# Three steps of a blockwise quantiser from VectorE to GpSimd, in a kernel of convolution, state-space mixing and a quantised linear layer

## The chip, the cores and the metric

One core of a Trainium2 chip runs the whole program. Its engines are TensorE (PE; PEld is its weight load), VectorE (DVE), ScalarE (ACT), GpSimd (POOL) and SyncE (SP), which issues the transfers. The metric is the device time of one execution in microseconds (us); less is better.

## The reference, cut to what matters

The input is u, 2 sequences of 4096 tokens with 256 channels. Two residual layers follow each other: a state-space mixer, and a linear layer on blockwise quantised activations.

```python
x = u + mixer(layernorm(u))          # projections, 4-tap convolution, chunked scan, gate, W_out
x = x + einsum('bsd,od->bso', quant(layernorm(x)), quant_w) + bias

# quant, for each block of 32 channels of a token:
amax  = max(abs(xb)); e = floor(log2(amax)); scale = exp2(e - 2) * exp2(0.5 * tanh(4 * delta))
xs    = xb / scale
q     = sign(xs) * fp4_round(clip(abs(xs), 0, 6))   # rounds to steps of 0.5, 1 or 2
y     = scale * q
```

In the kernel the activation's common factor exp2(0.5 * tanh(4 * delta)) is folded into the weights, so what is left of `scale` behind the rounding is a power of two for each block of 32.

## The kernel before, in words

The 8192 tokens are 16 **blocks** of 512. A block is worked on in 18 **slots** (`SLOTS`), written out engine by engine in a fixed order: 16 slots for the 16 pairs of heads, slot 10 (`"X"`) for the x channels and slot 14 (`"Z"`) for the gate channels of the next block. Every engine has a function `body(b, p, ...)` with a loop over the slots `v`; the order of its instructions is the order in the program, and engines wait for each other by counters (`Steps`: one semaphore for each engine and kind of work, counted up by each named step).

The work of a slot, for a pair of heads, has two tiles, b and c. For each, PE projects (L1335), ACT makes the last tap with the bias (L1045) and the third tap (L1053, into TAP), VectorE adds the first tap (L505) and the second (L508), and POOL adds the two halves (`add_taps`, L867). These are called the b taps and the c taps, and POOL's the b add and the c add. One slot later PE transposes the b tile ("tokens", L1318, needs the b add), multiplies the scores (L1389, need the c add), the states (L1367) and the decays (L1378); ACT takes the exponential (LM, L1063); VectorE does the scan (L516), the carry (L521) and the masked product MM (L527), and PE the outputs (L1405, L1410).

Between them lies the work of other blocks. In slots 15 (`a_weighted`, the product for XW, L883) and 16 (`a_gate`, L914) POOL prepares the next block. VectorE's small product DM (L573) stands in slot 5. The second layer of a finished block is done in two halves of 256 tokens, a 128x512 tile each:

- POOL (slots 5 to 9) puts the mixer's output together (`c_step`, its last step the gate, L933); PE multiplies it with W_out; VectorE adds the residual (`c_res`) and takes the statistics (slots 10 to 12); POOL makes the root (`c_root`); ACT normalises into QX (`c_norm`, slot 13 for half 0, slot 16 for half 1).
- VectorE quantises QX in place. `c_exponents` (slots 13 and 16): the block maxima and four 128x16 steps on QE (L606 to L611). `c_scale`: the product with the inverse scale and the common factor (L635) and the clip (L615). `round_bits` (L618), `round_clamp` (L622), `round_up` (L625), `round_down` (L628). `c_quantised`: the product with the step, into XQ as bfloat16 (L646).
- Half 0 does scale, clip, bits, clamp and both roundings in slot 14 and the product in slot 15. Half 1 does scale and clip in slot 0 of the next block, bits and clamp in slot 1, the roundings in slots 2 and 3, the product in slot 5.
- PE transposes XQ (L1318, slot 16 for half 0, slot 6 for half 1), ACT copies, PE multiplies with the quantised weights (L1472), VectorE adds to the residual (`c_out`, L651, slot 17 and slot 8), SP stores.

Block 0 runs with no second layer, block 1 with half 0 alone; for blocks 2 to 15 there are both. After the last block the remaining halves run one behind the other, with nothing beside them.

Of the kernel before, what the change touches and what calls it, by code (L numbers as in the profile page):

```python
# [5 lines left out]
ALU = mybir.AluOpType  # L6
# [4 lines left out]
P = 128  # L11
# [12 lines left out]
QB = 32  # L24
# [42 lines left out]
def build(nc, u, w_in, conv_w, conv_b, z_bias, d_skip, w_out, f_w, f_b, f_dw, f_da, constf, constb, out):  # L67
# [8 lines left out]
    with ExitStack() as ctx:  # L76
# [3 lines left out]
        def sem(name):  # L80
# [135 lines left out]
        c_dve = Steps(sem("c_dve"), "res0 stats0 aggr0 res1 stats1 aggr1 amax0 floor0 expo0 inv0 step0 xs0 clip0 "  # L216
                                    "bits0 clamp0 up0 q0 xq0 amax1 floor1 expo1 inv1 step1 "
                                    "out0 xs1 clip1 bits1 clamp1 up1 q1 xq1 out1", lead=1)
# [211 lines left out]
        def _(dve):  # L430
# [199 lines left out]
            def c_exponents(b, i):  # L630
                dve.wait_ge(n_act.sem, n_act.after(f"norm{i}", b))
                exponents(c_then(b), str(i), QX[:, :])

            def c_scale(b, i):
                c_then(b)(v_.scalar_tensor_tensor(split(QX[:, :]), split(QX[:, :]), FS[:, 2, 2 * NQB:2 * NQB + 1],  # L635
                                                  q_inv.unsqueeze(2).broadcast_to([P, 2 * NQB, QB]),
                                                  ALU.mult, ALU.mult), f"xs{i}")
                clipped(c_then(b), str(i))

            def c_quantised(b, i):  # L640
                dve.wait_ge(c_dve.sem, c_dve.after(f"q{i}", b))
                if i:
                    dve.wait_ge(c_pe.sem, c_pe.after("xqt0", b))
                else:
                    dve.wait_ge(c_pe.sem, c_pe.after("xqt1", b - 1))
                v_.tensor_tensor(split(XQ[:, :]), split(QX[:, :]),  # L646
                                 q_step.unsqueeze(2).broadcast_to([P, 2 * NQB, QB]), ALU.mult).then_inc(c_dve.sem, 1)
# [51 lines left out]
            def body(b, p, a=True, c=True, tail=True, ln=True):  # L699
                g0 = b * NP  # L700
                for v in range(SLOTS):
# [28 lines left out]
                    if v == 14 and c:  # L730
                        c_scale(b - 1, 0)
                        round_bits(c_then(b - 1), "0")
                        round_clamp(c_then(b - 1), "0")
                    if v == 15 and c:
                        c_quantised(b - 1, 0)
# [9 lines left out]
                    if v == 0 and tail:  # L745
                        c_scale(b - 2, 1)
                    if v == 1 and a:
                        a_halo(b + 1, 1 - p)
                    if v == 1 and tail:
                        round_bits(c_then(b - 2), "1")  # L750
                        round_clamp(c_then(b - 2), "1")
# [8 lines left out]
                    if v == 5 and tail:  # L760
                        c_quantised(b - 2, 1)
# [61 lines left out]
            c_scale(NBLK - 2, 1)  # L823
            round_bits(c_then(NBLK - 2), "1")
            round_clamp(c_then(NBLK - 2), "1")
            round_up(c_then(NBLK - 2), "1")
            round_down(c_then(NBLK - 2), "1")
            c_quantised(NBLK - 2, 1)
# [9 lines left out]
            c_scale(t, 0)  # L838
            round_bits(c_then(t), "0")
            round_clamp(c_then(t), "0")  # L840
            round_up(c_then(t), "0")
            round_down(c_then(t), "0")
            c_quantised(t, 0)
            c_exponents(t, 1)
            c_out(t, 0)
            c_scale(t, 1)
            round_bits(c_then(t), "1")
            round_clamp(c_then(t), "1")
            round_up(c_then(t), "1")
            round_down(c_then(t), "1")  # L850
            c_quantised(t, 1)
# [3 lines left out]
        def _(pool):  # L855
# [3 lines left out]
            for steps in (a_pool, h_pool, c_pool):  # L859
                pool.sem_inc(steps.sem, steps.turns(0))  # L860
# [74 lines left out]

            def c_root(b, i):
# [7 lines left out]
            def body(b, p, a=True, c=True, tail=True, ln=True):  # L944
                for v in range(SLOTS):
# [780 lines left out]
```

## Time and profile before

| | |
|---|---|
| time, median of 3 runs | 2019.55 us (2018.31 to 2021.78) |
| the profiled execution: time, span | 2019.89 us, 2018.1 us |
| TensorE's clock, mean granted share | 0.967 |
| transfers | 92.99 MB, 46 GB/s in the mean |

[...] Times in the rows are us from the span's start. A steady block is shown, the one whose slot 0 begins near 918 us. In the rows `out<-in` names the tiles written and read, and a bracket gives the idle time of the engine ahead of the instruction and what ended it.

### The profile page before, as it was taken

Reading aid. Unit: us, or ns where it says so; the run is one execution under the profiler, and the core shown is the slowest. Engines: PE = TensorE matmul, PEld = TensorE weight load, DVE = VectorE, ACT = ScalarE, POOL = GpSimd, SP = SyncE. Lnnn points to the kernel's source line nnn. Section 1 sums busy time; section 2 is a strip of 40 time slices with the busy share of each in tenths; the row PEclk is TensorE's granted clock in tenths of the full one; section 3 lists DMA queues with packets and bytes.
Section 4 is the critical chain, followed back from the end, with each engine's and each line's share of the span. In section 5 each row is a group of like instructions: output and inputs, shape, how many; then the busy total and the mean of one; then the engine's idle time right before and its main releaser. Section 6 shows DMA issues by size and latency. Waiting matters only on the chain.

```text
span 2018.1 us, 83276 instructions
## 1 busy us (share of the span) xinstructions
PE 1695.6 (84%) x36194; PEld 1341.8 (66%) x36194; DVE 1552.2 (77%) x2854; ACT 1340.3 (66%) x2382; POOL 1112.4 (55%) x998
## 2 busy tenths in 40 slices
PE   2398898989889898989989898898989898898973
PEld 1276776767777676767767676777767677776751
DVE  4477778778787877879787887878787797878673
ACT  3566777677776767776676767667676767766540
POOL 1134475655657465665747566565746556574632
PEclk9599999999999999999999999999999999999985
DMA  4100110202021120202112020202102020211102
GB/s 95 55 26 20 45 46 22 81 16 81 23 74 29 31 71 16 81 21 76 26 46 58 21 76 21 77 24 73 29 23 79 16 81 23 65 27 42 49 15 63
DMA packets 174053, 92.99 MB, mean 46 GB/s; under 512 B 78585, under 2 KB 169466, under 8 KB 173690
## 3 DMA queue, kind: packets, MB, share of 16 engines
q1 hardware_dynamic: 173690, 87.66, 15.6%
q8 instruction: 288, 4.72, 1.0%
q14 instruction: 75, 0.61, 0.1%
HBM read 51.43 MB, written 36.18 MB: 43 GB/s over the span
## 4 chain that ended last, share of the span: by engine, by line
DVE 37%; PE 26%; ACT 17%; POOL 9%; issue 9%; SPq 2%; DMA 1%; DVEq 0%; ACTq 0%; POOLq 0%
PE ps L1335 12%; DVE TAP L508 7%; DVE BC L505 7%; DVE MM L527 5%; POOL BC L867 5%; ACT TAP L1053 4%; ACT BC L1045 4%; PE ps L1318 3%; ACT LM L1063 2%; PE ps L1389 2%; PE ps L1455 2%; DVE SCR L516 2%; PE ps L1405 2%; DVE QM L622 1%; PE ps L1472 1%
## 5 line engine op out<-in xcount | busy, mean ns | idle before, releaser
L867 POOL TENSOR_TENSOR BC<-BC,TAP 128x512 f32<-128x512 f32 x512 | 682.9, 1334 | 705.9 <-DVE TAP L508 702.8
L1335 PE MATMUL ps<-UT,WALL 128*128 128x260 f16 x6912 | 870.6, 276 | 88.2 <-DVE TAP L508 86.1
L1335 PEld LDWEIGHTS ps<-UT,WALL 128*128 128x128 f16 x6912 | 640.1, 98 | 231.6 <-DVE TAP L508 115.6
L1045 ACT ACTIVATE BC<-ps,PAR 128x512 f32<-128x512 f32 x512 | 397.8, 777 | 443.9 <-PE ps L1335 440.9
L505 DVE SCALAR_TENSOR_TENSOR BC<-ps,PAR,BC 128x512 f32<-128x512 f32 x512 | 381.4, 745 | 105.0 <-ACT TAP L1053 101.3
L508 DVE SCALAR_TENSOR_TENSOR TAP<-ps,PAR,TAP 128x512 f32<-128x512 f32 x544 | 403.5, 742 | 0.0
L1053 ACT ACTIVATE TAP<-ps,PAR 128x512 f32<-128x512 f32 x544 | 369.3, 679 | 0.2 <-POOL BC L867 0.2
L516 DVE TENSOR_TENSOR_SCAN SCR<-D,ps 128x144 f32<-128x144 f32 x256 | 115.1, 450 | 152.9 <-PE ps L1367 151.6
L527 DVE TENSOR_TENSOR MM<-ps,LM 128x512 f32<-128x512 f32 x256 | 176.1, 688 | 65.6 <-ACT LM L1063 65.4
L1389 PE MATMUL ps<-BC 64*64 64x64 f32 x8192 | 178.4, 224 | 49.3 <-POOL BC L867 37.3
L1389 PEld LDWEIGHTS ps<-BC 64*64 64x64 f32 x8192 | 143.8, 134 | 110.2 <-POOL BC L867 94.1
L1063 ACT ACTIVATE LM<-ps 128x512 f32<-128x512 f32 x256 | 153.1, 598 | 31.7 <-PE ps L1378 31.2
L1318 PE MATMUL ps<-CF,BC 128*128 128x128 f32 x1024 | 161.2, 280 | 14.6 <-ACT LM L1063 8.3
L1058 ACT ACTIVATE BTK<-ps 128x512 f32<-128x512 f32 x256 | 152.3, 595 | 4.3 <-PE ps L1318 2.4
L1405 PE MATMUL ps<-BC,SCR 128*16 128x64 f32 x4096 | 112.0, 227 | 35.1 <-DVE MM L527 34.6
L1318 PEld LDWEIGHTS ps<-CF,BC 128*128 128x128 f32 x1024 | 115.3, 142 | 38.1 <-POOL BC L867 16.7
L1405 PEld LDWEIGHTS ps<-BC,SCR 128*16 128x16 f32 x4096 | 71.3, 112 | 83.1 <-issue 82.8
L1367 PE MATMUL ps<-XW,BTK 128*32 128x32 f32 x8192 | 118.0, 199 | 0.3 <-issue 0.3
L1378 PE MATMUL ps<-RM,RS 73*64 73x128 bf16 x2048 | 106.5, 225 | 0.7 <-issue 0.7
L1410 PE MATMUL ps<-MM,XD 128*32 128x64 f32 x4096 | 106.9, 221 | 0.0
L1069 ACT ACTIVATE YSB<-ps 128x192 f32<-128x192 f32 x256 | 86.1, 336 | 28.3 <-PE ps L1410 21.9
L1367 PEld LDWEIGHTS ps<-XW,BTK 128*32 128x32 f32 x8192 | 89.3, 112 | 17.8 <-issue 0.4
(143 smaller groups left out, 1931.6 us busy)
## 6 DMA issues: line engine op xcount, KB each, us to landing
yo_d<-YSB SPq DMA_DIRECT2D x256, 64.0 KB
LNU<-in_L_attn_u SPq DMA_DIRECT2D x16, 512.0 KB, 6.4
yd_d<-YSB SPq DMA_DIRECT2D x256, 32.0 KB
EU<-ecs_d SPq DMA_DIRECT2D x32, 256.0 KB
YDO<-yo_d SPq DMA_DIRECT2D x128, 64.0 KB
YDO<-yd_d SPq DMA_DIRECT2D x32, 256.0 KB
EU<-in_L_attn_u SPq DMA_DIRECT2D x16, 512.0 KB, 5.5
out<-XRB SPq DMA_DIRECT2D x32, 256.0 KB, 2.3
```

The costliest lines, as they stand in the source:

```text
L505: v_.scalar_tensor_tensor(halves(dst), tap(src, 0), par[:, 0:1], halves(dst), ALU.mult, ALU.add).then_inc(f_dve.sem, 1)
L508: v_.scalar_tensor_tensor(t, tap(src, 1), par[:, 1:2], t, ALU.mult, ALU.add).then_inc(f_dve.sem, 1)
L527: v_.tensor_tensor(halves(MM[:, :]), psS, halves(LM[:, :]), ALU.mult).then_inc(m_dve.sem, 1)
L867: g_.tensor_tensor(dst, dst, TAP[tile][:, :], ALU.add).then_inc(f_pool.sem, 1)
L1045: a_.activation(halves(dst), tap(src, 3), ACT.Identity, bias=par[:, 4:5], scale=par[:, 3:4]).then_inc(f_act.sem, 1)
L1053: a_.activation(halves(TAP[tile][:, :]), tap(src, 2), ACT.Copy, scale=par[:, 2:3]).then_inc(f_act.sem, 1)
L1063: a_.activation(LM[:, :], psT, ACT.Exp).then_inc(b_act.sem, 1)
L1318: return nc.tensor.transpose(dst, src, (ident if idt is None else idt))
L1335: i = mm(dst, w[:, k, wp, :], utp[:, k, up, cols], start=n == 0, stop=n == KT * len(PARTS) - 1, skip_group_check=quadrant)
L1367: i = mm(psN3[jn * 32:(jn + 1) * 32, :, 1 + 2 * sub:3 + 2 * sub], BTK[:, sub, jn * 32:(jn + 1) * 32], XW[:, sub, base:base + 32].rearrange ...
L1389: i = mm(psS[half * Q:(half + 1) * Q, h, sub * Q:(sub + 1) * Q], BC[e][h * NS:(h + 1) * NS, 0, t:t + Q], BC[e][h * NS:(h + 1) * NS, 1, t:t ...
L1405: mm(psY[sub * 32:sub * 32 + 16, Q + half * Q:2 * Q + half * Q], SCR[:, j, :, 2 * sub + half], BC[e][:, 1, t:t + Q], start=True, stop=True)
```

## The change

On POOL, three new functions work on QX: `q_scale` (the product with the inverse scale), `q_clip`, and `q_times` (the product with the step, into XQ). VectorE loses `c_scale` and `c_quantised`. Because POOL's product has two tensor inputs and no third factor, VectorE multiplies the common factor into the 128x16 inverse scale at the end of `c_exponents` ("fac"). A new function on VectorE, `c_binade`, waits for POOL's clip and then does the bits and the clamp.

| step | before | after |
|---|---|---|
| half 0: scale, clip | VectorE, slot 14, ahead of the scan | POOL, slot 14, behind the "fac" of slot 13 |
| half 0: bits, clamp | VectorE, slot 14, ahead of the scan | VectorE, slot 14, behind scan, carry and masked product |
| half 0: product into XQ | VectorE, slot 15, between b and c taps | POOL, slot 15, between b and c add |
| half 1: scale | VectorE, slot 0 | POOL, slot 17 of the block before, between b and c add |
| half 1: clip | VectorE, slot 0, behind the c taps | POOL, slot 0, between b and c add |
| half 1: bits, clamp | VectorE, slot 1 | the same |
| half 1: product into XQ | VectorE, slot 5, behind DM | POOL, slot 5, between b and c add |
| XW for the next block | POOL, slot 15, between b and c add | POOL, slot 15, behind the c add |

Those who waited for VectorE's XQ (PE's transposes, ACT's `c_norm`) now wait for a counter of POOL (`q_pool`).

```diff
@@ VectorE @@
             def c_exponents(b, i):
                 dve.wait_ge(n_act.sem, n_act.after(f"norm{i}", b))
                 exponents(c_then(b), str(i), QX[:, :])
-            def c_scale(b, i):
-                c_then(b)(v_.scalar_tensor_tensor(split(QX[:, :]), split(QX[:, :]), FS[:, 2, 2 * NQB:2 * NQB + 1],
-                                                  q_inv.unsqueeze(2).broadcast_to([P, 2 * NQB, QB]),
-                                                  ALU.mult, ALU.mult), f"xs{i}")
-                clipped(c_then(b), str(i))
-            def c_quantised(b, i):
...
-                v_.tensor_tensor(split(XQ[:, :]), split(QX[:, :]),
-                                 q_step.unsqueeze(2).broadcast_to([P, 2 * NQB, QB]), ALU.mult).then_inc(c_dve.sem, 1)
+                v_.tensor_scalar(q_inv, q_inv, FS[:, 2, 2 * NQB:2 * NQB + 1], None, ALU.mult).then_inc(c_dve.sem, 1)
+            def c_binade(b, i):
+                dve.wait_ge(q_pool.sem, q_pool.after(f"clip{i}", b))
+                round_bits(c_then(b), str(i))
+                round_clamp(c_then(b), str(i))
@@ VectorE, body, ahead of the scan @@
-                    if v == 14 and c:
-                        c_scale(b - 1, 0)
-                        round_bits(c_then(b - 1), "0")
-                        round_clamp(c_then(b - 1), "0")
-                    if v == 15 and c:
-                        c_quantised(b - 1, 0)
@@ VectorE, body, behind the c taps @@
-                    if v == 0 and tail:
-                        c_scale(b - 2, 1)
                     if v == 1 and tail:
-                        round_bits(c_then(b - 2), "1")
-                        round_clamp(c_then(b - 2), "1")
+                        c_binade(b - 2, 1)
...
-                    if v == 5 and tail:
-                        c_quantised(b - 2, 1)
...
                     if v == 14 and c:
+                        c_binade(b - 1, 0)
                         round_up(c_then(b - 1), "0")
                         round_down(c_then(b - 1), "0")
@@ POOL @@
+            def q_scale(b, i):
+                pool.wait_ge(c_dve.sem, c_dve.after(f"fac{i}", b))
+                g_.tensor_tensor(QX[:, :].rearrange("p (n q) -> p n q", q=QB), QX[:, :].rearrange("p (n q) -> p n q", q=QB),
+                                 QE[:, 1, :].unsqueeze(2).broadcast_to([P, 2 * NQB, QB]), ALU.mult
+                                 ).then_inc(q_pool.sem, 1)
+            def q_clip(b, i):
+                pool.wait_ge(q_pool.sem, q_pool.after(f"xs{i}", b))
+                g_.tensor_scalar(QX[:, :], QX[:, :], 6.0, -6.0, ALU.min, ALU.max).then_inc(q_pool.sem, 1)
+            def q_times(b, i):
+                pool.wait_ge(c_dve.sem, c_dve.after(f"q{i}", b))
+                if i:
+                    pool.wait_ge(c_pe.sem, c_pe.after("xqt0", b))
+                else:
+                    pool.wait_ge(c_pe.sem, c_pe.after("xqt1", b - 1))
+                g_.tensor_tensor(XQ[:, :].rearrange("p (n q) -> p n q", q=QB), QX[:, :].rearrange("p (n q) -> p n q", q=QB),
+                                 QE[:, 2, :].unsqueeze(2).broadcast_to([P, 2 * NQB, QB]), ALU.mult
+                                 ).then_inc(q_pool.sem, 1)
@@ POOL, body, between the b add and the c add @@
-                    if v == 15 and a:
-                        pool.wait_ge(f_pool.sem, f_pool.after("b", tv))
-                        a_weighted(b + 1, 1 - p)
+                    if v == 0 and tail:
+                        q_clip(b - 2, 1)
+                    if v == 5 and tail:
+                        q_times(b - 2, 1)
+                    if v == 14 and c:
+                        q_scale(b - 1, 0)
+                        q_clip(b - 1, 0)
+                    if v == 15 and c:
+                        q_times(b - 1, 0)
+                    if v == 17 and c:
+                        q_scale(b - 1, 1)
@@ POOL, body, behind the c add @@
+                    if v == 15 and a:
+                        pool.wait_ge(f_pool.sem, f_pool.after("c", tv))
+                        a_weighted(b + 1, 1 - p)
@@ POOL, behind the last block @@
+            q_clip(NBLK - 2, 1)
+            q_times(NBLK - 2, 1)
...
+            for i in range(2):
+                q_scale(NBLK - 1, i)
+                q_clip(NBLK - 1, i)
+                q_times(NBLK - 1, i)
@@ ACT, c_norm, and PE, c_transpose: the same for each wait @@
-                pe.wait_ge(c_dve.sem, c_dve.after(f"xq{i}", b))
+                pe.wait_ge(q_pool.sem, q_pool.after(f"xq{i}", b))
```

## Rows read from the trace of the kernel before

**Rows 1.** The page's first part: busy us, share of the span, instructions.
```profile
PE 1695.6 (84%) x36194; PEld 1341.8 (66%) x36194; DVE 1552.2 (77%) x2854; ACT 1340.3 (66%) x2382; POOL 1112.4 (55%) x998
```

**Rows 2.** Timeline of POOL, slot 15: start us, us, operation; idle before, releaser.
```profile
553.77 2.23 POOL L883 TENSOR_TENSOR XW<-XD,WDT 64x512 f32<-64x512 f32 x2
```

**Rows 3.** Chain of waits in a steady block: start us, us, what.
```profile
925.01 1.39 DVE QX L615
...
981.39 1.24 POOL YDO L933
...
1012.56 0.69 DVE MM L527
```

**Rows 4.** Groups by line: busy us, mean ns of one; idle before, releaser.
```profile
L867 POOL TENSOR_TENSOR BC<-BC,TAP 128x512 f32<-128x512 f32 x512 | 682.9, 1334 | 705.9 <-DVE TAP L508 702.8
...
L907 POOL TENSOR_SCALAR XC<-XC,DSK 128x512 f32<-128x512 f32 x32 | 50.5, 1578 | 0.0
...
L615 DVE TENSOR_SCALAR QX<-QX 128x512 f32<-128x512 f32 x33 | 27.3, 829 | 1.1
L646 DVE TENSOR_TENSOR XQ<-QX,QE 128x512 bf16<-128x512 f32 x32 | 25.2, 787 | 0.3
L635 DVE SCALAR_TENSOR_TENSOR QX<-QX,FS,QE 128x512 f32<-128x512 f32 x32 | 23.9, 746 | 0.6
```

**Rows 5.** Timeline of slots 0 and 1 of the same steady block.
```profile
922.92 0.74 DVE L505 SCALAR_TENSOR_TENSOR BC<-ps,PAR,BC 128x512 f32<-128x512 f32 x1
...
923.79 0.68 ACT L1053 ACTIVATE TAP<-ps,PAR 128x512 f32<-128x512 f32 x1
...
924.40 1.71 POOL L867 TENSOR_TENSOR BC<-BC,TAP 128x512 f32<-128x512 f32 x1 [3.56 <-DVE TAP L508]
...
927.63 0.60 ACT L1063 ACTIVATE LM<-ps 128x512 f32<-128x512 f32 x1 [0.23 <-PE ps L1378]
...
929.58 0.74 DVE L505 SCALAR_TENSOR_TENSOR BC<-ps,PAR,BC 128x512 f32<-128x512 f32 x1
```

**Rows 6.** Timeline of VectorE, slots 0 and 1 of block 1.
```profile
231.20 0.74 DVE L505 SCALAR_TENSOR_TENSOR BC<-ps,PAR,BC 128x512 f32<-128x512 f32 x1
...
237.29 0.74 DVE L505 SCALAR_TENSOR_TENSOR BC<-ps,PAR,BC 128x512 f32<-128x512 f32 x1
```

**Rows 7.** Timeline of POOL and VectorE in slot 5 of the steady block.
```profile
953.44 1.27 POOL L867 TENSOR_TENSOR BC<-BC,TAP 128x512 f32<-128x512 f32 x1 [2.40 <-DVE TAP L508]
...
955.83 0.28 DVE L573 TENSOR_TENSOR DM<-AB,MK 128x128 f32<-128x128 f32 x1
955.99 1.85 POOL L867 TENSOR_TENSOR BC<-BC,TAP 128x512 f32<-128x512 f32 x1 [1.28 <-DVE TAP L508]
```

**Rows 8.** Timeline of slots 14 to 17 of the steady block.
```profile
1009.53 0.17 DVE L611 TENSOR_SCALAR QE<-QE 128x16 int32<-128x16 int32 x1
...
1014.60 0.75 DVE L505 SCALAR_TENSOR_TENSOR BC<-ps,PAR,BC 128x512 f32<-128x512 f32 x1
...
1016.09 1.66 POOL L867 TENSOR_TENSOR BC<-BC,TAP 128x512 f32<-128x512 f32 x1 [7.04 <-DVE TAP L508]
...
1017.82 2.23 POOL L883 TENSOR_TENSOR XW<-XD,WDT 64x512 f32<-64x512 f32 x2
...
1018.29 0.39 PE L1318 MATMUL ps<-IDB,XQ 128*128 128x128 bf16 x4
...
1021.74 1.28 POOL L867 TENSOR_TENSOR BC<-BC,TAP 128x512 f32<-128x512 f32 x1 [0.34 <-DVE TAP L508]
...
1024.15 0.60 PE L1318 MATMUL ps<-CF,BC 128*128 128x128 f32 x4
```

**Rows 9.** Timeline of the end, PE and VectorE.
```profile
1963.06 0.59 PE L1318 MATMUL ps<-IDB,XQ 128*128 128x128 bf16 x4 [5.86 <-DVE XQ L646]
...
1995.85 0.43 DVE L618 TENSOR_SCALAR QM<-QX 128x512 int32<-128x512 int32 x1
...
1998.28 0.69 DVE L646 TENSOR_TENSOR XQ<-QX,QE 128x512 bf16<-128x512 f32 x1
```

More of the change, by code:

```diff
@@ L215, in build @@
         y_act = Steps(sem("y_act"), "ysb", lead=2)
-        c_dve = Steps(sem("c_dve"), "res0 stats0 aggr0 res1 stats1 aggr1 amax0 floor0 expo0 inv0 step0 xs0 clip0 "
-                                    "bits0 clamp0 up0 q0 xq0 amax1 floor1 expo1 inv1 step1 "
-                                    "out0 xs1 clip1 bits1 clamp1 up1 q1 xq1 out1", lead=1)
+        c_dve = Steps(sem("c_dve"), "res0 stats0 aggr0 res1 stats1 aggr1 amax0 floor0 expo0 inv0 step0 fac0 "
+                                    "bits0 clamp0 up0 q0 amax1 floor1 expo1 inv1 step1 fac1 "
+                                    "out0 bits1 clamp1 up1 q1 out1", lead=1)
+        q_pool = Steps(sem("q_pool"), "xs0 clip0 xq0 xs1 clip1 xq1", lead=1)
         c_act = Steps(sem("c_act"), "xqt0 xqt1", lead=1)
@@ L632, in c_exponents @@
                 exponents(c_then(b), str(i), QX[:, :])
-            def c_scale(b, i):
-                c_then(b)(v_.scalar_tensor_tensor(split(QX[:, :]), split(QX[:, :]), FS[:, 2, 2 * NQB:2 * NQB + 1],
-                                                  q_inv.unsqueeze(2).broadcast_to([P, 2 * NQB, QB]),
-                                                  ALU.mult, ALU.mult), f"xs{i}")
-                clipped(c_then(b), str(i))
-            def c_quantised(b, i):
[L641 to L645, printed above, removed]
-                v_.tensor_tensor(split(XQ[:, :]), split(QX[:, :]),
-                                 q_step.unsqueeze(2).broadcast_to([P, 2 * NQB, QB]), ALU.mult).then_inc(c_dve.sem, 1)
+                v_.tensor_scalar(q_inv, q_inv, FS[:, 2, 2 * NQB:2 * NQB + 1], None, ALU.mult).then_inc(c_dve.sem, 1)
[3 more added lines that the diff above has]
+                round_clamp(c_then(b), str(i))
             def c_out(b, i):
@@ L822, in _ @@
             masked(NG - 1)
-            c_scale(NBLK - 2, 1)
-            round_bits(c_then(NBLK - 2), "1")
-            round_clamp(c_then(NBLK - 2), "1")
+            c_binade(NBLK - 2, 1)
             round_up(c_then(NBLK - 2), "1")
             round_down(c_then(NBLK - 2), "1")
-            c_quantised(NBLK - 2, 1)
             c_out(NBLK - 2, 1)
@@ L837, in _ @@
             c_exponents(t, 0)
-            c_scale(t, 0)
-            round_bits(c_then(t), "0")
-            round_clamp(c_then(t), "0")
+            c_binade(t, 0)
             round_up(c_then(t), "0")
             round_down(c_then(t), "0")
-            c_quantised(t, 0)
             c_exponents(t, 1)
             c_out(t, 0)
-            c_scale(t, 1)
-            round_bits(c_then(t), "1")
-            round_clamp(c_then(t), "1")
+            c_binade(t, 1)
             round_up(c_then(t), "1")
             round_down(c_then(t), "1")
-            c_quantised(t, 1)
             c_out(t, 1)
@@ L858, in _ @@
             g_.memset(POW[:], -0.5).then_inc(zeroed, 1)
-            for steps in (a_pool, h_pool, c_pool):
+            for steps in (a_pool, h_pool, c_pool, q_pool):
                 pool.sem_inc(steps.sem, steps.turns(0))
@@ L1079, in c_norm @@
                 if i:
-                    act.wait_ge(c_dve.sem, c_dve.after("xq0", b))
+                    act.wait_ge(q_pool.sem, q_pool.after("xq0", b))
                 else:
-                    act.wait_ge(c_dve.sem, c_dve.after("xq1", b - 1))
+                    act.wait_ge(q_pool.sem, q_pool.after("xq1", b - 1))
                 act.wait_ge(c_pool.sem, c_pool.after(f"shift{i}", b))
```

## The prediction

> **What bounds the kernel now.** I read the page's busy shares first: PE is busy 84% of the 2018.1 us span, DVE 77%, ACT 66%, POOL 55% [rows 1]. No engine is full, so the pace is set by waits that go round between engines, and a shorter instruction is worth something only where it is the last thing waited for. Then the timeline of POOL: the product for XW in slot 15 comes at 553.77 and, four blocks later, at 1017.82 [rows 2, 8], so a block takes 464.05 / 4 = 116.0 us. The kernel is sixteen nearly equal blocks, and the question is what one block gains. Third, the chain of waits inside one block. The quantiser's clip stands on it (925.01, 1.39 us), so in slots 0 and 1 VectorE is what everybody waits for; around 981 POOL's gate is on it; at 1012.56 VectorE's masked product is [rows 3]. Last, the timeline of the four places where the change puts something.
>
> **Prices.** On VectorE the removed steps last 0.75 (scale), 0.83 (clip, mean) and 0.79 us (product) [rows 4]. The clip's mean hides two states: the bits step, of the same form, takes 0.43 where POOL idles [rows 9], but the clip of slot 0 takes 1.39 [rows 3], because POOL's add runs from 924.40, and that add lasts 1.71 instead of its mean 1.33 [rows 4, 5]. The two engines hold each other up. On POOL I price the scale and the last product at the plain 128x512 two-input product or sum, 1.27 to 1.33 [rows 4, 7]. No row shows a POOL clip with two operations and constants. The nearest is POOL's one-operation multiplication by a column, 1.58 [rows 4]; below I set the add's 1.27, above two such passes, 3.16. I take 1.58, the same form of instruction with one operation fewer. For a step from one engine to the next I add 0.1 us, and 0.04 between two VectorE steps (estimates, from the distance of the end of one row and the start of the next).
>
> **Slots 0 and 1, half 1 of the older block (14 blocks).** Scale and clip leave VectorE between its c taps of slot 0 and its b taps of slot 1. ACT's input for those b taps is ready at 923.79 + 0.68 = 924.5 [rows 5], and the clip ended at 926.4, so 1.9 us come free; but the next waits take part of it back. POOL's add loses the clip's hold and ends at 925.7 instead of 926.1, the score matmuls and decays follow, and ACT's LM (927.63, 0.60) can come at most the 0.23 earlier that ACT idled ahead of it: it ends at 928.0, the masked product follows at 928.1 and the c taps 0.6 behind, at 928.7 instead of 929.58 [rows 5]: 0.9 gained. Block 1 has no quantiser work here and is a second measure: from c taps to c taps 237.29 - 231.20 = 6.09 us [rows 6] against 929.58 - 922.92 = 6.66 [rows 5]: 0.57. I take 0.75, the middle, and keep 0.57 and 0.9. POOL's own scale (slot 17) and clip (slot 0) lie between its b and c adds; in slot 0 POOL idles 3.56 ahead of its c add [rows 5], so a clip of 1.58, even of 3.16, is covered there; were it not, the score matmuls of slot 1 would wait for the rest. Bits and clamp stay in slot 1 and cost what they cost.
>
> **Slot 5, the product of half 1 (14 blocks).** POOL's b add ends at 953.44 + 1.27 = 954.71 and its c add starts at 955.99 [rows 7]: a gap of 1.28, in which the new product (1.27 to 1.33) just fits; if it were not covered, the c add would be late by what sticks out. The c add lasts 1.85 there, because VectorE's DM and XQ products hold it; DM (955.83, 0.28) remains, XQ goes. With XQ gone the add ends up to 0.57 sooner, and 0.22 if DM now waits for the new product and then holds the add. I take 0.3. The Trainium skill, "SBUF — State Buffer", section "Who interferes with whom", says that a VectorE instruction with two SBUF inputs contends with a GpSimd instruction that reads SBUF, and that the later one blocks fully. The 1.85 us add agrees. By that rule DM is held by the new product and the lower 0.22 holds: the sum below would be 8.9 us instead of 10.0.
>
> **Slots 14 to 17, half 0 and the scale of half 1 (15 blocks).** Before, VectorE works without a gap from the last exponent step (ends 1009.70) to the b taps of slot 15 at 1014.60. After: the extra 128x16 product costs 0.18 (as the 0.17 row) to 1009.9; POOL, which idles 7.04 us here, scales from 1010.0 to 1011.3 and clips to 1013.0; meanwhile VectorE does scan, carry and masked product, the latter at about 1011.3 instead of 1012.56. Bits to rounding take 1998.28 - 1995.85 = 2.43 [rows 9], from 1013.1 to 1015.5. So the b taps of slot 15 are late by 0.9, and PE's next projection behind them. POOL's b add starts 1.49 after the taps, at 1017.0; without XQ on VectorE it lasts 1.27 instead of 1.66 and ends at 1018.3 (17.75 before). The product follows to 1019.6, and PE, whose transposes of XQ stand ahead of its c projection in slot 16, starts them at 1019.7 instead of 1018.29: 1.4 late. In return the c add no longer stands behind XW: 1019.6 to 1020.9, against 1020.05 at the earliest before. XW then holds POOL to 1023.2, so the b add of slot 16 starts there and not at 1021.74, ends at 1024.5, and PE's next token transposes, 1024.15 before, come at 1024.6 [rows 8]. PE's lateness of 1.4 is absorbed in the wait for the c add, which before cost it about as much. The 1.3 us by which the masked product is early helps ACT in the same slots. What is left: 0.4 late on PE, 0.2 for the extra product behind the exponents of slot 16, less what ACT gains: I take 0.2 lost per block. With a clip at 1.27 all of this comes 0.3 sooner, 0.1 gained; with one at 3.16 it is 1.6 later, 1.8 lost. The scale in slot 17 lies between POOL's two adds.
>
> **The end.** Half 1 of block 14: scale and clip are done early, PE gets XQ at 1962.4 instead of 1963.06 [rows 9]: 0.65 gained. The two halves of the last block run alone, with nothing to hide behind: scale 0.75 -> 1.3, clip 0.43 -> 1.58, product 0.69 -> 1.3, and hops. Half 0 becomes 2.7 later; half 1 starts its scale without waiting for half 0's output, and the end is 2.4 later. Together 1.7 lost.
>
> **Sum.** 14 x (0.75 + 0.3) = 14.7 gained, 15 x 0.2 = 3.0 lost, 1.7 lost: 10.0 us gained, 0.5%. The profiled execution took 2019.89 us (span 2018.1, 1.8 around it), 0.34 over the median 2019.55: 2019.9 - 10.0 = 2010.
>
> **Rivals.** (1) *POOL's clip is dear; slower.* In slot 14 VectorE waits for it, and each us more is lost in 15 blocks and twice at the end: 17 us per us. At 3.16 the time is 2010 + 17 x 1.58 = 2037. It decides from 1.58 + 10.0 / 17 = 2.2 us on. For it: POOL's one-input multiplication (1.58) is already dearer than its two-input sum (1.33). Against: nothing else runs on POOL there. The Trainium skill, "GPSIMD Engine Reference", section "Performance versus the Vector engine", calls GpSimd the wrong engine for plain elementwise work, about twice as slow; 1.33 against 0.79 here agrees. 0.2, and 0.1 for a clip between 2.0 and 2.4, no change. (2) *The gain of slots 1 and 5 is given back later in the block*, where the chain goes over POOL (981.39 [rows 3]) and PE: then only the losses stay, 4.7 us, 2024.6. Against: these waits start from what moved, not from a clock, and the transfers are not waited for in a block. 0.1. (3) *The early masked product counts in full.* ACT is on the chain in slots 15 and 16; if it sets them, 0.7 is gained instead of 0.2 lost, 15 x 0.9 = 13.5 more: 1996.5. Against: PE's late XQ. 0.15. The forecast itself: 0.45.
>
> **Numbers.** A measurement of this kernel tells about 0.2% (4 us) from no change. Faster: forecast and (3), 0.6. Same: the half-dear clip and most of (2), 0.17. Slower: (1) and the rest of (2), 0.23. Range: all bounds for the better give 14 x (0.9 + 0.57) + 15 x 0.1 - 1.1 = 21 gained, 1999, and (3) lies at 1996.5; all for the worse 14 x (0.57 + 0.22) - 15 x 1.8 - 4.9 = 21 lost, 2041. Cutting off the dearest clips: 1997 to 2031. The forecast's own range is 2001 to 2015.
>
> **What would show it.** Right: c taps of slots 0 and 1 about 5.9 us apart; POOL's c add of slot 5 at 1.3 to 1.6 us; a POOL clip near 1.6; b taps of slot 15 some 5.8 us after the exponents; block period 115.1. Wrong: a clip above 2.2 us, VectorE idle before the bits of slot 14 for more than 1.2 us, or PE idle before the XQ transposes of slot 16 that the c add doesn't absorb.

## The result and the profile after

| | before | after |
|---|---|---|
| time, median of 4 runs | 2020.66 us (2018.31 to 2023.52) | 1988.33 us (1987.79 to 1992.11) |
| the profiled execution: time, span | 2019.89, 2018.1 us | 1987.79, 1985.9 us |
| TensorE's clock, mean granted share | 0.967 | 0.965 |

The span reaches from the first to the last instruction. The kernel before has one run more here than in the table ahead of the change. The ratio is 0.9843, with a 95% interval of 0.9825 to 0.9862: 32 us faster. The forecast was 2010, its range 1997 to 2031: the sign was right, the time lies 9 us under the range.

The page's first part shows the work that changed engines: VectorE 60 us less than in [rows 1], POOL 65 more, PE as before.

```profile
PE 1692.8 (85%) x36194; PEld 1341.2 (68%) x36194; DVE 1492.7 (75%) x2790; ACT 1333.1 (67%) x2382; POOL 1177.4 (59%) x1094
```

The groups by line of POOL: busy us, mean ns of one; idle before, releaser. L840 is the add, L880 the multiplication by a column, L925 the product into XQ, L911 the scale, L917 the clip.

```profile
L840 POOL TENSOR_TENSOR BC<-BC,TAP 128x512 f32<-128x512 f32 x512 | 665.0, 1299 | 598.7 <-DVE TAP L509 596.2
...
L880 POOL TENSOR_SCALAR XC<-XC,DSK 128x512 f32<-128x512 f32 x32 | 50.5, 1577 | 0.0
...
L925 POOL TENSOR_TENSOR XQ<-QX,QE 128x512 bf16<-128x512 f32 x32 | 33.6, 1050 | 10.4 <-DVE QX L629 10.4
L911 POOL TENSOR_TENSOR QX<-QX,QE 128x512 f32<-128x512 f32 x32 | 33.5, 1048 | 18.3 <-DVE QE L634 18.2
...
L917 POOL TENSOR_SCALAR QX<-QX 128x512 f32<-128x512 f32 x32 | 19.6, 613 | 2.8
```

The clip takes 0.61 us, where 1.58 was forecast and 1.27 was the lower bound; scale and product take 1.05, where 1.27 to 1.33 was forecast.

The timeline of POOL gives the period of a block: XW in slot 15 at 549.13 and four blocks later at 1005.07, 455.94 / 4 = 113.99 us. Before it was 116.0 [rows 2, 8]: 2.0 us gained per block. One of these four blocks is a long one (114.62, from slot 10 to slot 10); in the block shown below the c taps of slot 0 lie 1023.67 - 909.99 = 113.68 us apart, before 1039.00 - 922.92 = 116.08: 2.40 gained.

```profile
549.13 2.22 POOL L856 TENSOR_TENSOR XW<-XD,WDT 64x512 f32<-64x512 f32 x2
```

Timeline of slots 0 and 1 of a steady block. From c taps to c taps 915.72 - 909.99 = 5.73 us instead of 6.66 [rows 5]: 0.93 gained. The c add that lasted 1.71 lasts 1.28; the clip lies in POOL's idle time.

```profile
907.99 0.61 POOL L917 TENSOR_SCALAR QX<-QX 128x512 f32<-128x512 f32 x1
...
909.99 0.74 DVE L506 SCALAR_TENSOR_TENSOR BC<-ps,PAR,BC 128x512 f32<-128x512 f32 x1
...
911.47 1.28 POOL L840 TENSOR_TENSOR BC<-BC,TAP 128x512 f32<-128x512 f32 x1 [2.87 <-DVE TAP L509]
...
915.72 0.74 DVE L506 SCALAR_TENSOR_TENSOR BC<-ps,PAR,BC 128x512 f32<-128x512 f32 x1
```

Timeline of slot 5. From the start of the b add to the end of the c add 943.40 - 939.58 = 3.82 us instead of 4.40 [rows 7]: 0.58 gained. At the c taps of slot 6, 0.49 of it is left: by VectorE's timeline they come 5.67 us behind those of slot 5, before 6.16. The product ends at 941.86, before VectorE's DM starts, so DM is not held and does not hold the c add.

```profile
939.58 1.27 POOL L840 TENSOR_TENSOR BC<-BC,TAP 128x512 f32<-128x512 f32 x1 [2.40 <-DVE TAP L509]
...
940.81 1.05 POOL L925 TENSOR_TENSOR XQ<-QX,QE 128x512 bf16<-128x512 f32 x1
...
941.97 0.28 DVE L574 TENSOR_TENSOR DM<-AB,MK 128x128 f32<-128x128 f32 x1
942.13 1.27 POOL L840 TENSOR_TENSOR BC<-BC,TAP 128x512 f32<-128x512 f32 x1 [0.27 <-DVE TAP L509]
```

Timeline of slots 14 to 17, the rows that answer to [rows 8].

```profile
995.20 0.17 DVE L612 TENSOR_SCALAR QE<-QE 128x16 int32<-128x16 int32 x1
995.41 0.23 DVE L634 TENSOR_SCALAR QE<-QE,FS 128x16 f32<-128x16 f32 x1
...
995.73 1.05 POOL L911 TENSOR_TENSOR QX<-QX,QE 128x512 f32<-128x512 f32 x1 [1.01 <-DVE QE L634]
...
996.86 0.61 POOL L917 TENSOR_SCALAR QX<-QX 128x512 f32<-128x512 f32 x1
997.01 0.69 DVE L528 TENSOR_TENSOR MM<-ps,LM 128x512 f32<-128x512 f32 x1 [0.27 <-ACT LM L1073]
997.62 0.42 DVE L619 TENSOR_SCALAR QM<-QX 128x512 int32<-128x512 int32 x1
...
999.98 0.75 DVE L506 SCALAR_TENSOR_TENSOR BC<-ps,PAR,BC 128x512 f32<-128x512 f32 x1
...
1001.45 1.50 PE L1345 MATMUL ps<-UT,WALL 128*128 128x260 f16 x12 [1.51 <-DVE TAP L509]
1001.48 1.28 POOL L840 TENSOR_TENSOR BC<-BC,TAP 128x512 f32<-128x512 f32 x1 [4.01 <-DVE TAP L509]
...
1002.71 1.05 POOL L925 TENSOR_TENSOR XQ<-QX,QE 128x512 bf16<-128x512 f32 x1
...
1003.91 0.38 PE L1328 MATMUL ps<-IDB,XQ 128*128 128x128 bf16 x4 [0.44 <-POOL XQ L925]
...
1005.07 2.22 POOL L856 TENSOR_TENSOR XW<-XD,WDT 64x512 f32<-64x512 f32 x2
...
1007.37 1.27 POOL L840 TENSOR_TENSOR BC<-BC,TAP 128x512 f32<-128x512 f32 x1
...
1008.70 0.66 PE L1328 MATMUL ps<-CF,BC 128*128 128x128 f32 x4 [0.28 <-POOL BC L840]
```

The reader is to see two things. The clip ends at 997.47, just before the masked product lets go of VectorE: the bits (997.62) wait for nothing, their row has no bracket. And from the last exponent step to the next tokens it is 1008.70 - 995.20 = 13.50 us instead of 1024.15 - 1009.53 = 14.62 [rows 8]: 1.12 gained, where the forecast had these tokens 0.45 late. What these slots gain as a whole is read from the c taps of slot 13 to the c taps of slot 0 of the next block: 32.70 us before, 31.70 after, 1.00 gained. Here are both stretches by windows: start and end, length, busy us (and instructions) of PE, PEld, DVE, ACT and POOL, TensorE's granted clock, the DMA share and GB/s. All thirteen such stretches that begin in blocks 1 to 13 take 32.67 to 32.90 before and, but for one of 31.97, 31.69 or 31.70 after.

```profile
1006.30:1039.00 32.70, 26.59 (x572) 20.99 (x572) 27.15 (x48) 21.84 (x36) 15.16 (x12) 1.00 0.06 16
```
```profile
991.97:1023.67 31.70, 26.76 (x572) 20.91 (x572) 25.86 (x47) 21.50 (x36) 19.01 (x17) 1.00 0.07 16
```

The end, from the timeline: PE gets half 0 of the last block behind scale, clip and product that nothing hides. From POOL's first step of that block (before 1978.36, after 1945.03) to the end of the span it takes 40.9 us instead of 39.7: 1.1 lost.

```profile
1964.82 0.43 DVE L619 TENSOR_SCALAR QM<-QX 128x512 int32<-128x512 int32 x1 [1.86 <-POOL QX L917]
...
1967.24 1.05 POOL L925 TENSOR_TENSOR XQ<-QX,QE 128x512 bf16<-128x512 f32 x1 [2.46 <-DVE QX L629]
```

### The profile page after: what moved, and what is told of

The parts are those of the page before. It is cut to its first block, busy times and chain, and to the rows that moved or that the text cites. A ratio compares the mean times of both kernels' runs of the same rounds, so it can differ in the third digit from the quotient of the medians.

```text
span 1985.9 us, 83267 instructions
## 1 busy us (share of the span) xinstructions
PE 1692.8 (85%) x36194; PEld 1341.2 (68%) x36194; DVE 1492.7 (75%) x2790; ACT 1333.1 (67%) x2382; POOL 1177.4 (59%) x1094
## 4 chain that ended last, share of the span: by engine, by line
PE 33%; DVE 31%; ACT 17%; POOL 8%; issue 8%; SPq 1%; DMA 1%; ACTq 0%; DVEq 0%; POOLq 0%
PE ps L1345 17%; DVE TAP L509 7%; DVE BC L506 7%; DVE MM L528 5%; ACT TAP L1063 5%; PE ps L1328 4%; POOL BC L840 4%; ACT BC L1055 4%; PE ps L1399 3%; ACT LM L1073 3%; PE ps L1465 2%; PE ps L1377 2%; PE ps L1415 2%; PE ps L1388 1%; DVE QM L623 1%
## 5 line engine op out<-in xcount | busy, mean ns | idle before, releaser
L840 POOL TENSOR_TENSOR BC<-BC,TAP 128x512 f32<-128x512 f32 x512 | 665.0, 1299 | 598.7 <-DVE TAP L509 596.2
L840 POOL TENSOR_TENSOR XC<-XC,TAP 128x512 f32<-128x512 f32 x32 | 40.7, 1272 | 96.7 <-DVE TAP L509 96.7
```

The lines of the kernel that those rows point to most:

```text
L840: g_.tensor_tensor(dst, dst, TAP[tile][:, :], ALU.add).then_inc(f_pool.sem, 1)
```

## Experiments

Fourteen kernels ran, each beside the kernel before. The ratios stand against the kernel before (2020 to 2023 us there); one hundredth is 20 us.

### One half at a time

`e_half1`: half 1 alone on POOL (slots 17, 0 and 5), half 0 and XW as before. `e_half0`: half 0 alone (slots 14 and 15) with XW moved, half 1 as before. In short:

```diff
 # e_half1, POOL
-                    if v == 14 and c:
-                        q_scale(b - 1, 0)
-                        q_clip(b - 1, 0)
-                    if v == 15 and c:
-                        q_times(b - 1, 0)
 # e_half0, POOL
-                        q_clip(b - 2, 1)
-                        q_times(b - 2, 1)
-                        q_scale(b - 1, 1)
 # VectorE does these steps again, in each case at its places of before
```

> Half 1 alone on POOL (scale in slot 17, clip in slot 0, product in slot 5); half 0 and XW as in the kernel before. Theory A (the terms of the forecast are right and the prices of POOL were too high): the after trace shows 0.93 us gained in slots 0 and 1 and 0.49 in slot 5, so 14 x 1.42 = 20 us: about 2000. Rival B (nearly all of the gain is VectorE's clip and product no longer holding POOL's adds, whatever happens in slots 14 to 17): most of the 32 us, about 1992.

> Half 0 alone on POOL (slots 14 and 15, XW behind the c add); half 1 on VectorE as before. Theory A: slots 14 to 17 gain 0.7 to 0.9 us a block, 15 blocks, less 1 at the end: about 2009. Rival B: at most 5 us, 2015 or more. Forecast on record: a loss of 3 us here, 2024.

Measured: half 1 alone 0.9912 (0.9893 to 0.9932), 2003.9 us; half 0 alone 0.9934 (0.9918 to 0.995), 2008.05 us: theory A in both, though half 1 alone is 4 us slower than its "about 2000". The parts add up: 0.0088 + 0.0066 = 0.0154 of the 0.0157 gained. Half 1 is worth some 18 us, where the forecast had 14.7 and a part of the end; half 0 with XW's move is worth some 13, where the forecast had 3.0 lost. The term that is most in error is that of slots 14 to 17; from the c taps of slot 13 to those of slot 0, half 0 alone takes 31.56 us, half 1 alone 32.83.

### XW's place

`e_xw_back`: the changed kernel with XW ahead of the c add in slot 15 again. `e_xw_alone`: the kernel before with XW behind the c add, nothing else.

```diff
 # e_xw_back
-                    if v == 15 and a:          # behind the c add
-                        pool.wait_ge(f_pool.sem, f_pool.after("c", tv))
-                        a_weighted(b + 1, 1 - p)
 # ahead of it, behind q_times:
+                    if v == 15 and a:
+                        pool.wait_ge(f_pool.sem, f_pool.after("b", tv))
+                        a_weighted(b + 1, 1 - p)
```

> The changed kernel with XW's product (2.2 us) put back ahead of the c add in slot 15. Theory A: the c add and with it the score matmuls come up to 2.2 us later, 1.0 to 1.7 lost a block: 2003 to 2013. Rival B (XW's place is worth nothing, since the b add of slot 16 then waits less): 1987 to 1992.

> The kernel before, with XW's product moved behind POOL's c add of slot 15 and nothing else. Theory A (XW's place is worth much only because the quantiser's product now stands ahead of the same c add; before, PE's late quantiser transposes covered most of the wait): 0.2 to 0.7 us per block, 2009 to 2017 us. Rival B (XW's place alone is what slots 14 to 17 gain, whoever quantises: the 22 us that the changed kernel lost when XW went back): 1998 to 2004 us. Rival C (XW's move is worth nothing alone, since the next b add then waits for it): 2018 to 2022 us.

Measured: with XW back 0.9944 (0.9927 to 0.9962), 2010.06 us, 20 us of the gain gone. XW moved alone: 0.999 (0.9979 to 1.0), 2020.06 us, no change that can be told, rival C. From the c taps of slot 13 to those of slot 0 it is 33.05 us with XW back, 1.35 more than in the changed kernel, and 32.60 with XW moved alone, 0.10 less than before. So the move gains next to nothing of its own; it pays because the product now stands ahead of the same c add. (Not run: scale and clip on POOL, the product on VectorE and XW ahead of the c add.) In the timeline of `e_xw_back` product and XW hold the c add until 899.87, it joins the next b add in one row, and PE's scores idle 1.71 us for it:

```profile
896.56 1.05 POOL L925 TENSOR_TENSOR XQ<-QX,QE 128x512 bf16<-128x512 f32 x1
...
897.57 2.22 POOL L856 TENSOR_TENSOR XW<-XD,WDT 64x512 f32<-64x512 f32 x2
...
899.87 2.50 POOL L840 TENSOR_TENSOR BC<-BC,TAP 128x512 f32<-128x512 f32 x2
...
901.18 0.69 PE L1399 MATMUL ps<-BC 64*64 64x64 f32 x32 [1.71 <-POOL BC L840]
```

### The clip's price

The first attempt gave the clip its limits from a tile's columns, `LIM[:, 0:1]` and `LIM[:, 1:2]`, because the 1.58 that the forecast had taken is that of a multiplication by a column.

```diff
-                g_.tensor_scalar(QX[:, :], QX[:, :], 6.0, -6.0, ALU.min, ALU.max)
+                g_.tensor_scalar(QX[:, :], QX[:, :], LIM[:, 0:1], LIM[:, 1:2], ALU.min, ALU.max)
```

> The changed kernel, with POOL's clip taking its two limits from columns of a tile, the form whose one-operation row (1.58 us) gave the price in the forecast. Theory A: such a clip lasts 1.6 us or more; at 1.6 VectorE's bits of slot 14 start 0.9 later than now, 0.5 to 0.9 lost a block and 2 at the end: 1998 to 2004; at 3 us about 2025. Rival B: no change beyond 4 us, 1985 to 1992.

Measured: 0.9844 (0.9824 to 0.9864), 1988.75 us. The clip takes 0.76, not 1.6: the column is not what makes the multiplication dear, and this run says nothing on a dear clip. The next one does: half 0's clip in three passes.

```diff
                 g_.tensor_scalar(QX[:, :], QX[:, :], 6.0, -6.0, ALU.min, ALU.max).then_inc(q_pool.sem, 1)
+                if not i:
+                    for name in ("again", "clip"):
+                        pool.wait_ge(q_pool.sem, q_pool.after("first0" if name == "again" else "again0", b))
+                        g_.tensor_scalar(QX[:, :], QX[:, :], 6.0, -6.0, ALU.min, ALU.max).then_inc(q_pool.sem, 1)
```

> The changed kernel, with half 0's clip done three times over on POOL in slot 14 (the limits are the same, so the output is too): scale and clips together then last 1.05 + 3 x 0.61 = 2.9 us there, the 1.3 + 1.58 at which the prediction had priced scale and clip. Theory A (the forecast's structure of slots 14 to 17 holds and POOL's price was the mistake: VectorE's bits wait for the clip, and each us more is lost in 15 blocks and once at the end): 1.2 to 1.3 us more, less the 0.1 to 0.2 that the clip now ends before the bits could start, makes 14 to 20 us: 2002 to 2009 us, block period about 115.0. Rival B (there is cover in slot 14 that the forecast did not see, and the price did not matter): 1987 to 1993 us, period 114.0.

Measured: 0.9974 (0.9961 to 0.9986), 2017.3 us; against the kernel before's 2020.66 the ratio makes 2015 us. That is slower than theory A's 2002 to 2009. The timeline of slots 14 and 15: the last pass ends at 1007.41, the bits start behind it, the b taps of slot 15 at 1009.82.

```profile
1003.74 0.17 DVE L612 TENSOR_SCALAR QE<-QE 128x16 int32<-128x16 int32 x1
...
1004.26 1.05 POOL L911 TENSOR_TENSOR QX<-QX,QE 128x512 f32<-128x512 f32 x1 [1.01 <-DVE QE L634]
...
1006.10 1.31 POOL L921 TENSOR_SCALAR QX<-QX 128x512 f32<-128x512 f32 x2
...
1007.44 0.43 DVE L619 TENSOR_SCALAR QM<-QX 128x512 int32<-128x512 int32 x1 [1.20 <-POOL QX L921]
...
1009.82 0.75 DVE L506 SCALAR_TENSOR_TENSOR BC<-ps,PAR,BC 128x512 f32<-128x512 f32 x1
...
1011.29 2.08 PE L1349 MATMUL ps<-UT,WALL 128*128 128x260 f16 x12 [2.81 <-DVE TAP L509]
```

Scale and clips reach from 1004.26 to 1007.41, 3.15 us instead of 1.74: 1.4 us more cost 26. The forecast had 3.0 for them; its b taps were to come 5.8 us after the exponents, and come 1009.82 - 1003.91 = 5.91 after them here.

Not all of the 26 us is the wait. PE stands idle for 2.81 us ahead of its projection behind those b taps, 1.51 in the changed kernel, and the projection takes 2.08 instead of 1.50: TensorE's granted clock fell here. The same stretch by windows, from the c taps of slot 13 to those of slot 0, in this block and in one where the clock stayed at 1.00:

```profile
1000.51:1034.07 33.56, 27.96 (x572) 22.22 (x572) 25.86 (x47) 21.80 (x36) 20.25 (x19) 0.95 0.06 15
```
```profile
1232.00:1264.57 32.57, 26.77 (x572) 20.91 (x572) 25.86 (x48) 21.66 (x36) 20.24 (x19) 1.00 0.06 16
```

Of the thirteen stretches the clock fell in eight, to 0.50 (1.2 GHz, the lower of its two levels) at its lowest; they take 33.55 to 33.85 us. In the other five it stayed at 1.00, with the same idle time of PE ahead of the projection; they take 32.57 to 32.60. So the longer wait costs 0.87 us per block, some 13 us, just under theory A's 14 to 20, and a fall 1.0 to 1.3 more where it comes. In the kernel before and in the changed one none of the thirteen has a fall. The profiled execution is the fastest of the ten and has the highest mean clock, 0.961; the others have 0.953 to 0.959, the changed kernel 0.965 to 0.968. The waits behave about as forecast with the price as forecast: 0.13 us per block gained in these slots where the clock stays, where the forecast had 0.2 lost. That the whole time, too, comes within 5 us of the forecast is in part luck, for the forecast had no term for the clock.

`e_clip_order` asks why the price was wrong: the same clip with its two operations in the other order. It came after the clamp on POOL (next part but one) had taken 1.93.

```diff
-                g_.tensor_scalar(QX[:, :], QX[:, :], 6.0, -6.0, ALU.min, ALU.max)
+                g_.tensor_scalar(QX[:, :], QX[:, :], -6.0, 6.0, ALU.max, ALU.min)
```

> The changed kernel, with the clip's two operations on POOL in the other order, max with -6 first, then min with 6 (the same result). Theory A (POOL's price of the two-constant form depends on the order: 0.61 us for min then max, as the clip has it, 1.93 for max then min, as the clamp of the run before had it): 1.93 in slot 14, 1.3 us more than the changed kernel and as much as the clip done three times over, and once more in the second half of the last block: 2008 to 2020 us, so the clip near the prediction's upper bound takes the gain away. Rival B (the order is not it; the clamp's 1.93 came from its tile or its constants): 0.61, 1986 to 1992 us.

Measured: 0.9968 (0.9956 to 0.998), 2014.69 us. Theory A holds: minimum first 0.61, maximum first 1.92. Here, too, the clock fell, in nine of the thirteen stretches; the other four take 32.48 us, 0.78 more than in the changed kernel. The clip's line (duration in ns, smallest, median, largest) and the bits in slot 14:

```profile
L917 POOL TENSOR_SCALAR QX<-QX x32: 1915/1922/1927, 316.2 to 1998.2; 128x512 f32<-128x512 f32 x32
```
```profile
1010.01 0.43 DVE L619 TENSOR_SCALAR QM<-QX 128x512 int32<-128x512 int32 x1 [1.11 <-POOL QX L917]
```

### The products

`e_prod`: the changed kernel with both products back on VectorE (`c_quantised` at its places in slots 15 and 5), scale and clip on POOL.

```diff
 # POOL
-                        q_times(b - 2, 1)
-                        q_times(b - 1, 0)
 # VectorE, slots 5 and 15
+                        c_quantised(b - 2, 1)
+                        c_quantised(b - 1, 0)
```

> The changed kernel, with both products with the step back on VectorE (slots 5 and 15), scale and clip still on POOL, XW behind the c add. Theory A (slot 5 gains its 0.3 to 0.5 us because VectorE's product no longer holds POOL's c add, and slot 15 gains some 0.4 to 0.7 because the product leaves VectorE between rounding and taps): both gains go, 14 x 0.4 + 15 x 0.5 = 13 us lost, 1996 to 2006 us. Rival B (the products cost the same on either engine; scale, clip and XW's place make the whole gain): 1986 to 1991 us.

Measured: 0.9869 (0.9853 to 0.9886), 1996.28 us, 5 us of the 32 gone if the ratios are compared; the intervals overlap a little. It lies at the good edge of theory A, less than the 13 us expected. In slot 15 the b add is held again, 1.65 instead of 1.28, but the XQ transposes no longer wait for POOL (their row, 1009.79, shows no idle time), and the stretch from slot 13 to slot 0 takes 31.71 us in most blocks, as in the changed kernel. So the product's place is worth nothing in slot 15; what is lost lies in slot 5, and, in two of the thirteen stretches, in a fall of the clock. Scale, clip and XW's place make most of the gain.

### What is left in slots 16 and 1, and a faster version

The chain of waits of the changed kernel shows three small steps in slot 16 that take 3.2 us beside POOL's add and its two GZ gates:

```profile
1010.78 0.76 DVE QE L608
1011.56 1.20 DVE QE L609
1012.79 1.21 DVE QE L610
```

They are 128x16 and take 0.17 each where POOL is quiet, so some 2.6 us are added. `e_gate` does the gates in slots 0 and 1 of the next block instead, `e_gate3` both in slot 3.

```diff
-                    if v == 16 and a:
-                        a_gate(b + 1, 1 - p, 0)
-                        a_gate(b + 1, 1 - p, 1)
+                    if v == 0 and not first_block(b):   # e_gate3: both at v == 3
+                        a_gate(b, p, 0)
+                    if v == 1 and not first_block(b):
+                        a_gate(b, p, 1)
```

> The changed kernel, with POOL's two GZ gates (2.5 us) taken out of slot 16 and done in slots 0 and 1 of the next block, before that block needs them. Theory A (in slot 16 VectorE's small exponent steps of 128x16, 0.17 each where POOL is quiet, take 0.75, 1.19 and 1.20 because the add and the gates hold them, and they stand on the chain): up to 2 us per block, 1958 to 1975 us, with these steps at 0.2 to 0.7. Rival B (the gates' hold only moves to slots 0 and 1, where VectorE is the one that everybody waits for): 1985 to 1995 us. Rival C (POOL has no room in slots 0 and 1, and its adds come late there): above 1995 us.

> The changed kernel, with POOL's two GZ gates taken out of slot 16 as before, but done together in slot 3 of the next block, between the b add and the c add, where POOL idles 3.24 us. Theory A (what counts is that they leave slot 16; in slots 0 and 1 they cost nothing more): 1967 to 1975 us, as with the gates in slots 0 and 1. Rival B (in slots 0 and 1 a gate still stands ahead of POOL's adds, the c add of slot 0 above all, and costs there): 1950 to 1967 us. Rival C (the gates hold VectorE's small steps of slot 3, or the c add there comes late): above 1975 us.

Measured: gates in slots 0 and 1 0.975 (0.9735 to 0.9764), 1972.17 us; in slot 3 0.9822 (0.9806 to 0.9839), 1985.86 us. The first is 19 us under the changed kernel by the ratios (16 by the medians), theory A, though 1.0 us per block instead of 2: the stretch from slot 13 to slot 0 takes 30.69 us. By the groups by line of `e_gate` the step of L609 is free:

```profile
L609 DVE TENSOR_SCALAR QE<-QE 128x16 int32<-128x16 int32 x33 | 5.8, 175 | 1.1
```

In slot 3 it is free too, but rival C holds: the gates there hold VectorE's 128x128 difference, 1.18 instead of 0.29, and the chain of slot 3 behind it. The timeline of `e_gate3`:

```profile
924.02 2.66 POOL L887 TENSOR_TENSOR GZ<-GZ,ZS 128x512 f32<-128x512 f32 x2
924.38 1.18 DVE L558 TENSOR_TENSOR AB<-AB 128x128 f32<-128x128 f32 x1
```

The clamp of half 1 in slot 1 still takes 1.38 on VectorE, held by the c add. `e_clamp` does it on POOL behind that add, `e_gate_clamp` with the gates in slots 0 and 1 too.

```diff
 # VectorE, half 1
-                round_clamp(c_then(b), "1")
 # POOL, slot 1, behind the c add
+                g_.tensor_scalar(QM[:, :], QM[:, :], 1.0, 4.0, ALU.max, ALU.min).then_inc(q_pool.sem, 1)
```

> The changed kernel, with half 1's clamp of slot 1 on POOL as well, behind the c add (the same two-constant form as the clip, 0.61 us there, against 1.38 on VectorE, where the c add holds it). Theory A (VectorE sets the pace in slots 0 to 2, and what the clamp leaves is gained): 0.5 to 1.2 us in 14 blocks, 1971 to 1982 us. Rival B (POOL's add of slot 2 now comes late behind the clamp, or VectorE's next step is held in its place): 1984 to 1992 us.

> The changed kernel with both: the gates in slots 0 and 1, half 1's clamp on POOL behind the c add of slot 1 and so behind the second gate. Theory A (the two edits work in different places, so their gains add): 1953 to 1966 us. Rival B (gate and clamp together fill POOL in slot 1, and the second edit gives nothing): 1968 to 1978 us.

Measured: 0.9862 (0.9843 to 0.9881), 1994.2 us, and 0.9773 (0.975 to 0.9796), 1973.68 us. No gain in either; the first lies 2 us over the range of its rival B. POOL's clamp takes 1.93, three times the clip of the same form, and delays POOL's b add of slot 2. With the order turned, `4.0, 1.0, ALU.min, ALU.max`:

> The kernel with half 1's clamp on POOL in slot 1, now min with 4 first and then max with 1 (the same result). Theory A (order sets the price): the clamp takes 0.61 instead of 1.93, POOL's add of slot 2 is no longer late behind it, and the time is 4 to 14 us under that of the changed kernel, 1974 to 1985 us. Rival B (the order is not it): 1.93 again, 1988 to 1996 us. Rival C (0.61, but no gain, since PE and ACT set the pace in slot 2): 1986 to 1990 us.

> The same clamp (min first) with the two gates in slots 0 and 1. Theory A: 0.61, and its gain adds to that of the gates: 1956 to 1968 us. Rival B (no gain beside the gates): 1969 to 1975 us.

Measured: 0.9831 (0.9805 to 0.9856), 1988.16 us, and 0.9759 (0.9735 to 0.9783), 1973.33 us. The clamp takes 0.61, and still there is no gain that can be told: rivals C and B. VectorE is ready earlier in slot 2, and its scan then waits for PE. The clamp's group in `e_clamp` (1928 ns) and in `e_clamp_min` (614), and the scan in the timeline of `e_clamp_min`:

```profile
L926 POOL TENSOR_SCALAR QM<-QM 128x512 f32<-128x512 f32 x16 | 30.8, 1928 | 5.3 <-DVE QM L619 4.1
```
```profile
L926 POOL TENSOR_SCALAR QM<-QM 128x512 f32<-128x512 f32 x16 | 9.8, 614 | 5.3 <-DVE QM L619 4.1
```
```profile
918.13 0.45 DVE L517 TENSOR_TENSOR_SCAN SCR<-D,ps 128x144 f32<-128x144 f32 x1 [0.77 <-PE ps L1391]
```

The fastest version is the one with the gates in slots 0 and 1; with the clamp added it can't be told from that.

## Why the prediction was wrong

**The step that failed: the price of the clip.** The prediction took 1.58 for it, "the same form of instruction with one operation fewer", and 1.27 as the lower bound; it took 0.61. With it the term of slots 14 to 17, 0.2 lost per block, turned into 1.00 gained. The nearest row was near only in name: same class of instruction, same shape, but a multiplication by a column; and the form with two constants has two prices, by the order of its operations.

What the price is worth, `e_clip3` and `e_clip_order` show: where the clock stays, 0.87 us per block for 1.41 us more of scale and clip, and 0.78 for 1.31 us more of clip: 0.6 us per us in both. The forecast charged a whole us in 15 blocks and twice at the end, its 17. So its 3.0 us for scale and clip, measured 1.74, is worth some 0.8 us per block, 12 of the 22 us that it was off; about three quarters of that is the clip. By their times alone the two kernels lose 26 / 1.4 = 19 and 25 / 1.31 = 19 us for each us, close to the forecast's 17; but the falls of the clock are in that.

**Scale and product at 1.27 to 1.33.** They took 1.05. A nearer row stood in the groups of before: XW, POOL's product with a broadcast operand, 2.23 for two of 64x512 [rows 2]. I read it as XW's time and not as the price of its form. It bears on the scale in slot 14, which is in the 3.0 above, and on the products in slots 15 and 5.

**Slots 14 to 17, 0.2 lost per block.** 1.00 gained. About 0.8 of the 1.2 between them is the price; with that put right some 0.4 is left, and no run splits it. With the three prices lower the bits wait for nothing, the b taps of slot 15 come 4.6 us after the exponents instead of the 5.8 forecast, and the XQ transposes, forecast 1.4 late, come 1003.91 - 995.20 = 8.71 us after the last exponent step, where before it was 8.76 [rows 8]. That XW's move gives back what the product takes was in the forecast, and `e_xw_back` with `e_prod` bears it out: without the move 20 us are lost, with it the product costs nothing in slot 15.

**Slots 0 and 1, 0.75 gained.** 0.93, just over the bound of 0.9; the 5.9 us from c taps to c taps that were to show it are 5.73. **Slot 5, 0.3 gained.** 0.58 at POOL's add, the upper bound, and 0.49 at the next c taps: the product ends before DM starts, so DM holds nothing. The 0.22 by the rule of the Trainium skill would have needed the two to overlap, and at 1.05 they do not. **The end, 1.7 lost.** Its last block, forecast 2.4 later, loses 1.1; what half 1 of block 14 gains was not read by itself.

**The sum.** By the shown block 14 x (0.93 + 0.49) = 19.9 gained, 15 x 1.00 = 15.0 gained, 1.1 lost: 33.8. The spans differ by 32.2, of which 1.5 are there at the very first taps (110.73 before, 109.23 after), ahead of everything that the change touches: 30.7 are left for it. So the mean block gains less than the shown one. The mean of 13 blocks, by POOL's column multiplication of slot 10 from 292.94 to 1771.67 (before 294.70 to 1801.71), is 113.75, 2.17 less than before instead of 2.40; some of these blocks take up to 0.9 longer than 113.68, and why they do stays open.

**The rivals.** (1), the dear clip, did not happen, but its mechanism is shown, at a lower rate: where the clock stays, a dearer clip costs 0.6 us per block for each us, not 1; the fall of TensorE's clock, which (1) did not have, comes on top. (2), the gain given back in slots 6 to 13, falls: half 1 alone keeps its 18 us. (3), 1996.5, lies nearest, and its sign in slots 14 to 17 was right; its reason was not tested by itself, and the price accounts for most of the difference to the forecast in these slots.

**The Trainium skill.** The prediction cited "GPSIMD Engine Reference", "Performance versus the Vector engine", for a POOL about twice as slow, and set an add's 1.33 beside a product's 0.79; the product into XQ itself takes 1.05 on POOL against 0.79 [rows 4]. The Trainium skill, in the section "Engine selection" of "GPSIMD Engine Reference", which I passed over, limits that to operations with two inputs and calls those with one roughly line-rate. The clip at 0.61 beside VectorE's bits at 0.43 [rows 9] agrees roughly. The same clip with its operations exchanged (1.92) and the column multiplication (1.58) do not: they have one input as well.

## What to carry to other kernels

Price an instruction by a row of the same operations with the same operands, in the same order; where there is none, a row of the same form is no bound, and the bounds have to reach well below it. Before a step is put on another engine's queue, look what follows it there: the product in slot 15 cost nothing only because XW made room, and XW's move alone paid nothing. When a run with a term put back agrees with the forecast, look whether anything else moved in it too, here TensorE's clock: compare blocks in which it did with blocks in which it did not. And a gain on the engine that seems to set the pace counts only up to the next waiting engine, which is why the clamp's 1 us in slot 1 gave nothing and the gates' hold in slot 16 gave 19 us.

## What was not expected of the hardware

POOL's form with two constants, 128x512 in float32, has two prices: minimum then maximum 0.61 us (clip on QX, clamp on QM), maximum then minimum 1.92 (the same two tiles, the constants exchanged with the operations). Why the order matters no run shows. With the limits in columns, minimum first, it takes 0.76. In either order all 32 clips of a run lie within 12 ns of one another, in the full blocks and at the end, where they run alone.

A product of POOL with a broadcast operand (1.05) is cheaper than one with two full tiles (the GZ gates, 1.27 in the median of the changed kernel).

In `e_clip3` TensorE stood idle for 2.7 to 2.8 us ahead of the same projection in blocks of both kinds, those in which its granted clock then fell to 0.50 and those in which it stayed at 1.00. So this idle time alone does not decide whether the clock falls; what does, no run here shows.

A VectorE step of 128x16 (0.17) takes 1.19 behind a POOL gate, and one of 128x128 with two inputs 1.18 instead of 0.29. The Trainium skill, "SBUF — State Buffer", section "Who interferes with whom", has these kinds of VectorE instructions contend with GpSimd and the later one wait for the whole of the other; the rows agree. VectorE's taps, with one of their inputs in PSUM, keep their 0.74 beside POOL's XW product.
